# One wait for each gather in place of one for every four, in the edge stage of a graph layer

### What does this kernel compute?

```python
def _L0_gnn_ref(h, Wq, Wk, Wv, Wo, gamma, beta, edge_src, edge_dst):
    q = (h @ Wq).reshape(N, HEADS, DK)          # N = 6250, HEADS = 8, DK = DV = 32
    k = (h @ Wk).reshape(N, HEADS, DK)
    v = (h @ Wv).reshape(N, HEADS, DV)
    scores = jnp.einsum('ehd,ehd->eh', q[edge_dst], k[edge_src]) / jnp.sqrt(jnp.float32(DK))
    m = jax.ops.segment_max(scores, edge_dst, num_segments=N)
    ex = jnp.exp(scores - m[edge_dst])
    denom = jax.ops.segment_sum(ex, edge_dst, num_segments=N)
    agg = jax.ops.segment_sum(ex[:, :, None] * v[edge_src], edge_dst, num_segments=N)
    attn_out = agg / (denom[:, :, None] + 1e-09)
    o = attn_out.reshape(N, HEADS * DV) @ Wo
    y = o + h
    ...
```

### What was edited?

The wait on `stepped` and the increment of `passed` (a semaphore that nothing waits on) move from the loop over quads into the loop over the four places of a quad, and the wait is for the gather's own place. The sixteen places of turn 0 are gathered earlier, in the prepare phase. Turns 1 and 2 have no wait, before or after.

```diff
             def turn(i, k, u):
                 for q in range(QUADS):
-                    if i >= 3:
-                        pool.wait_ge(stepped, (i - 3) * GROUP + 4 * q + 4)
-                    pool.sem_inc(passed, 1)
                     for j in range(4 * q, 4 * q + 4):
+                        if i >= 3:
+                            pool.wait_ge(stepped, (i - 3) * GROUP + j + 1)
+                        pool.sem_inc(passed, 1)
                         nc.gpsimd.indirect_dma_start(
                             out=RING[:, u * GROUP + j, :], out_offset=None, in_=m.kv_d[:, :],
                             in_offset=bass.IndirectOffsetOnAxis(ap=m.SRC[:, i * GROUP + j:i * GROUP + j + 1], axis=0)
                         ).then_inc(kv_in[u * QUADS + q], 16)
```

### Where does the old version spend its time?

One profiled execution on the slowest core, in us unless ns is written; L12 is line 12 of the kernel. 1 busy time (PEld: TensorE's weight loads), 2 busy tenths in 40 slices (PEclk: granted clock), 3 DMA queues, 4 the chain that ended last, 5 costly groups with the idle time before them and its releaser, 6 DMA issues. The chain is left out here.

```text
span 2215.2 us, 34794 instructions
## 1 busy us (share of the span) xinstructions
PE 1811.0 (82%) x6863; PEld 1123.4 (51%) x6864; DVE 1382.6 (62%) x2648; ACT 1089.6 (49%) x2759; POOL 993.6 (45%) x1104
## 2 busy tenths in 40 slices
PE   7999954888788887887887887888788889945997
PEld 3444423555454554554554554555454548833665
DVE  5755435666766776676676666667666767973111
ACT  3444422555555554554555555555555558962221
POOL 3111243555555555555555555555555504422442
PEclk9999977888988999988888899889899899977999
DMA  7555673666666666666666566666666607961110
GB/s 243 188 187 193 209 218 111 180 183 181 194 170 188 186 190 188 187 180 182 178 188 189 168 184 192 182 175 193 180 186 190 180 26 198 242 182 36 57 57 28
DMA packets 215275, 374.91 MB, mean 169 GB/s; under 512 B 33761, under 2 KB 139466, under 8 KB 215162
## 3 DMA queue, kind: packets, MB, share of 16 engines
q0 software_dynamic: 70592, 232.25, 36.6%
q1 hardware_dynamic: 140522, 139.01, 21.1%
q10 hardware_dynamic: 4080, 2.76, 0.4%
HBM read 311.06 MB, written 63.65 MB: 169 GB/s over the span
## 5 line engine op out<-in xcount | busy, mean ns | idle before, releaser
L967 POOL DMA_INDIRECT arena<-kv_rows,source x816 | 784.7, 962 | 700.2 <-PE PACC L1116 463.6
L1096 PE MATMUL PQ<-block_rows,arena 128*128 x1664 | 579.2, 442 | 99.2 <-DVE arena L1254 38.2
L1017 ACT ACTIVATE block_rows<-PACC x832 | 319.9, 385 | 668.7 <-PE PACC L1116 246.0
L1110 PE MATMUL PACC<-arena 128*128 (+1 forms) x1664 | 626.0, 461 | 19.1 <-DVE PACC L1328 8.0
L1096 PEld LDWEIGHTS PQ<-block_rows,arena 128*128 128x128 f32 x1664 | 336.1, 217 | 184.9 <-issue 129.2
L1268 DVE TENSOR_TENSOR arena<-arena,PSM 128x1056 f32<-128x1056 f32 x208 | 259.2, 1247 | 112.8 <-remote 79.7
L1116 PEld LDWEIGHTS PACC<-arena 1*128 1x128 bf16 x832 | 76.1, 92 | 480.8 <-issue 480.8
L1110 PEld LDWEIGHTS PACC<-arena 128*128 128x128 f32 x1664 | 280.8, 207 | 62.6 <-issue 44.7
L1254 DVE TENSOR_TENSOR arena<-PQ,arena 128x1024 f32<-128x1024 f32 x208 | 254.1, 1222 | 53.0 <-issue 24.6
L1116 PE MATMUL PACC<-arena 1*128 1x1 bf16 x832 | 144.0, 173 | 167.0 <-ACT block_rows L1017 152.7
L520 PE MATMUL PP<-w_project,arena 128*128 128x512 f32 x588 | 264.9, 600 | 3.6 <-DVE arena L682 3.6
(11 more groups left out here) (267 smaller groups left out, 2050.1 us busy)
## 6 DMA issues: line engine op xcount, KB each, us to landing
arena<-rel_rows SPq DMA_DIRECT2D x104, 256.0 KB
arena<-kv_rows,source POOLq DMA_INDIRECT x832
kv_rows<-arena SPq DMA_DIRECT2D x49, 260.0 KB
w_project<-chunk_tables SPq DMA_DIRECT2D x52, 132.0 KB
xn_rows<-arena SPq DMA_DIRECT2D x49, 128.5 KB
xn_rows<-arena SPq DMA_DIRECT2D x49, 128.0 KB, 1.9
mix_v_rows<-arena SPq DMA_DIRECT2D x49, 128.0 KB
mix_k_rows<-arena SPq DMA_DIRECT2D x49, 128.0 KB
```

The costliest lines, as they stand in the source:

```text
L967: nc.gpsimd.indirect_dma_start(out=RING[:, u * GROUP + j, :], out_offset=None, in_=m.kv_d[:, :], in_offset=bass.IndirectOffsetOnAxis(ap=m. ...
L1017: nc.scalar.activation(m.QA[:, ds(w // 4, AW)], PA[:, ds(bank(w % 4), AW)], ACT.Copy).then_inc(shut, 1)
L1096: ins = nc.tensor.matmul(PQ[:, q % 2, j * D:(j + 1) * D], OHT[:, q // 2, 4 * (q % 2) + j, :], m.QA[:, ds(start, D)], start=True, stop=True)
L1110: nc.tensor.matmul(PA[:, ds(bank(v % 4), AW)], OH[:, q // 2, 4 * (q % 2) + j, :], m.arena[:, ds(place + (4 * q + j) * KVW + D, AW)], start ...
```

### What were the times without the change?

| | |
|---|---|
| median of three timed runs | 1880.38 us |
| span of the profiled execution | 2215.2 us |
| busy in it: PE, DVE, ACT, POOL | 1811.0, 1382.6, 1089.6, 993.6 us |
| gathers (L967) | x816, 962 ns each on average, 784.7 us busy, 700.2 us idle ahead of them |
| DMA queue of the gathers | 232.25 MB, 36.6% of 16 engines |

### Faster or slower?

The edit cost 0.8% of the run time.

The kernel takes 1896.18 us after the change (median of 4 runs, 1893.87 to 1901.05) beside 1880.93 us before (4 runs); the ratio is 1.008, with a 95% interval of 1.0065 to 1.0095. It is 15.25 us slower.

What follows compares the result with a forecast made beforehand. The prediction took the PE chain with its neighbours, not the gathers, to set the edge stage's pace. Earlier gathers gained 0 us and met waits cost nothing, summing to 0 us: 1879 us, 8 times in 10 between 1866 and 1890.

Steps and rivals of the forecast that it cites:

- no wait to give back: VectorE's multiply in the edge stage: the last gather of a quad starts up to 3.75 us earlier, gaining 0 us.
- nothing to be seen: GpSimd's gathers: 612 added waits and as many increments; an already met wait leaves the gap at 0.30 us.
- 20.0 us a turn: GpSimd in the edge stage: 16 gathers of 1.25 us, staying under the estimated 21.9 us a turn.
- The count of 612: GpSimd's gathers: the change adds 3/4 of 816 = 612 waits and as many increments.
- The forecast rival of 0.19 us for each new wait: GpSimd's turn grows to 23.0 us, 54 us over 49 turns, 1934 us; slower by over 0.2% had chance 0.16.
- The transfers are spread more evenly, the bytes stay the same. The sum is 0 us.: DMA transfers of the edge stage: more even spread, same bytes; all effects of the change together 0 us.
- less bunched gathers: Other transfers and PE's partners get through sooner, tenths of a microsecond a turn, 1865 to 1875 us; faster by over 0.2%: 0.24.
- its usual idle time of about 5 us: GpSimd before the change: idles about 5 us after the four back-to-back gathers of a quad.

### Why was the prediction wrong?

The main cause: ScalarE gets its relative positions late. SyncE loads them (`rel_rows`) twice a turn, and ScalarE makes from them the one-hot tables that TensorE needs. With a wait of its own for each gather, the gathers of a turn's first quad no longer start together behind the issue of that load but are spread ahead of it and over it, and the load lands later. From 1.5 to 4.5 us behind its issue SyncE's queue moves 0.38 MB in place of 0.58, ScalarE waits 58.6 us for the load in place of 31.0, and TensorE and VectorE wait 15.1 us for ScalarE in place of 2.1. The proof is that the load issued 6.1 us earlier, with all waits of the gathers as the change has them, brings 1896.18 us down to 1876.16, and that putting the single wait of the first quad back, alone, brings 1876.24.

Point by point:

- VectorE's multiply, the first reader of a gathered place, was said to have "no wait to give back": right. It waited for no gather before or after, and the earlier gathers bought nothing.
- The new waits and increments were said to cost "nothing to be seen", with GpSimd at 20.0 us a turn under the pace of a turn: held, as far as the runs show (a turn lasts 22.49 us before). The count of 612 is right for the increments only; the waits grow by 588, since turns 1 and 2 have none. With all of them in the kernel, but the old start of the gathers, it took 1885.51 us, about 4 us over before; with the change's gathers and the early load it took 1876.16. The forecast rival of 0.19 us for each new wait, 54 us in all, did not appear.
- "The transfers are spread more evenly, the bytes stay the same. The sum is 0 us.": this is the step that failed. It looked for the cost and gain of a moved transfer at its own reader only. The bytes are the same, but they now meet another load, issued by another engine, whose reader had no slack. That term is about 15 us, not 0. The sign was wrong too: less bunched gathers were named as the way to a faster kernel, since they would let other transfers through sooner. The bunch had left a pause, and the load was using it.
- The slack was misread because of the trace. In the profiled execution that the prediction was read from, with a span of 2215.2 us beside timed runs of 1880 us, ScalarE's one-hot line had waited for `rel_rows` 5 times, 13.3 us in all, and in 31 of the 44 turns in the middle GpSimd stood still for over 4 us ahead of a quad, which the prediction took for its usual idle time of about 5 us. In the later profile of the same kernel, with a span of 1878.9 us, GpSimd's median pauses ahead of the four quads of a turn are 0.99, 1.60, 0.30 and 0.30 us, and ScalarE reaches that load about as it lands: at 796.19 us it is issued, at 801.01 us the one-hot line starts without waiting, 4.82 us later, and in other turns it waits (31 times in all). There was no slack to lose.

The Trainium skill, page "DMA: Bandwidth & Descriptors", section "Queues, rings and completion order", says that a DMA engine takes turns among the queues that have work, a packet at a time. The trace agrees in direction: in one window of 3 us behind an issue of the load in each kernel, where the gathers held 28.5% of the engines' time in place of 20.2%, SyncE's queue had 52.1% in place of 75.8%.

What stays open is why the load slows down by so much. The bytes do not trade one for one: over 13 turns the gathers gained 0.08 MB in these 3 us (0.17 to 0.25) and SyncE's queue lost 0.20 (0.58 to 0.38), and no run here shows why. With all four waits of a quad on its last place, the kernel took some 4 us more than before; its lost time lies in five turns in which the load came late, but why it came late there was not taken apart.

### What carries over to other kernels?

A transfer that is moved off its own critical path still lands on other transfers. Before freeing a producer to run earlier, list the loads that are issued in the time it moves into, and see which of their readers start just as they land: those have no slack to give, and a delay of their load turns a free move into a loss. Here the remedy was to issue that load earlier, which made both forms of the wait equal and a little faster than before (0.998); putting back the one wait that kept the gathers off the load did as much.

### What was not expected of the hardware?

- A load of 256 KB that SyncE issues beside a steady run of gathers (the first of a turn's two) had a median of 4.8 us from issue to landing (3.5 to 10.1) in the kernel before. Whether its reader waits turned on the pause of GpSimd at its issue: with 0.98 us the reader waited 31 times, with 2.24 us 11 times.
- With the gathers spread over the load the total of both queues fell: 0.63 MB in the 3 us from 1.5 us behind its issue after the change (medians of 0.38 and 0.25), 0.75 MB before it (0.58 and 0.17).
- Where nothing holds them up, gathers cost GpSimd a median of 0.95 us and a gap of 0.30 us each, whether a met wait stands between them or not, in all six kernels.
